# Attention and a routed FFN on one core: the attention result's transposes go from TensorE to a DMA

**Profile.** How to read it: one execution, slowest core, us unless ns; L and a number is a source line. 1 busy time by engine, 2 the same in 40 slices (tenths; PEclk the granted TensorE clock), 3 DMA queues, 4 the chain that set the end, 5 groups by cost and what they waited for, 6 DMA issues and landing times. The chain is left out here.

```text
span 1292.9 us, 53648 instructions
## 1 busy us (share of the span) xinstructions
PE 1150.3 (89%) x19576; PEld 978.4 (76%) x19576; DVE 911.5 (70%) x2515; ACT 712.0 (55%) x1419; POOL 939.8 (73%) x989
## 2 busy tenths in 40 slices
PE   4689999999999898999623899999999999999995
PEld 1477777888777777777413788888888888888884
DVE  3599999999999999999888544445544444445542
ACT  2377888988888888998533233333333333333331
POOL 3168999999999999999922376776666767666653
PEclk8599999999999999999655899999999999999998
DMA  8323343234333333333355587778687677887860
GB/s 226 78 69 83 95 136 114 89 107 120 104 105 110 108 107 113 102 117 98 103 166 136 119 138 130 135 134 138 127 141 134 133 133 137 133 138 132 137 108 1
DMA packets 201706, 153.09 MB, mean 118 GB/s; under 512 B 101658, under 2 KB 179570, under 8 KB 201330
## 3 DMA queue, kind: packets, MB, share of 16 engines
q0 software_dynamic: 32592, 56.75, 25.6%
q1 hardware_dynamic: 160770, 81.89, 24.3%
q10 hardware_dynamic: 8096, 11.01, 3.3%
HBM read 63.58 MB, written 44.04 MB: 83 GB/s over the span
## 5 line engine op out<-in xcount | busy, mean ns | idle before, releaser
L1302 PE MATMUL psum<-xT,xall 128*128 128x256 f16 x3408 | 386.0, 274 | 15.8 <-DMA xT<-grow 15.4
L1302 PEld LDWEIGHTS psum<-xT,xall 128*128 x3408 | 334.5, 98 | 56.0 <-issue 16.4
L1364 POOL DMA_INDIRECT out<-late,sidx x142 | 229.6, 1617 | 158.5 <-DVE late L1353 109.0
L1310 ACT ACTIVATE sg<-psum 128x512 f32<-128x512 f32 x142 | 84.6, 596 | 283.9 <-PE psum L1302 202.6
L1282 POOL DMA_INDIRECT grow<-moe_rows,gidx x142 | 153.7, 1082 | 86.9 <-DVE gidx L1154 44.0
L1315 DVE SCALAR_TENSOR_TENSOR late<-psum,sg 128x512 f32<-128x512 f32 x142 | 98.1, 691 | 167.9 <-ACT sg L1310 107.7
L1336 PE MATMUL psum<-w2s,hT 128*128 x1704 | 197.7, 273 | 2.4 <-DVE w2s L1390 2.1
L1336 PEld LDWEIGHTS psum<-w2s,hT 128*128 128x128 f16 x1704 | 166.6, 98 | 22.2 <-issue 2.9
L1326 DVE TENSOR_TENSOR hT<-late,hT 128x512 f16<-128x512 f32 x142 | 98.6, 695 | 98.8 <-ACT hT L1322 82.8
L1322 ACT ACTIVATE hT<-late 128x512 f16<-128x512 f32 x142 | 89.4, 630 | 112.3 <-DVE late L1315 100.9
L672 POOL TENSOR_TENSOR pT<-sc,pT 128x1024 f16<-128x1024 f32 x64 | 136.5, 2133 | 10.3 <-ACT pT L668 10.1
(11 more groups left out here) (263 smaller groups left out, 2286.8 us busy)
## 6 DMA issues: line engine op xcount, KB each, us to landing
stk<-qk SPq DMA_DIRECT2D x384, 64.0 KB, 2.8
moe_rows<-hrows SPq DMA_DIRECT2D x64, 256.0 KB, 3.7
out<-xall SPq DMA_DIRECT2D x64, 128.0 KB, 3.3
raw<-in_w ACTq DMA_DIRECT2D x26, 256.0 KB, 3.5
xall<-in_x ACTq DMA_DIRECT2D x16, 256.0 KB, 4.0
raw<-in_w SPq DMA_DIRECT2D x8, 512.0 KB, 8.7
xall<-in_x SPq DMA_DIRECT2D x8, 384.0 KB, 8.3
grow<-moe_rows,gidx POOLq DMA_INDIRECT x142
```

What stands on the lines that cost most here:

```text
L1302: i = k.e.matmul(bank[:, n * LONG:(n + 1) * LONG], w13s[:, bass.ds(ex_reg * (G * 4 * I) + ((2 * c + b_) * 2 * I + col), P)], xT[:, k.x, a, ...
L1310: done(k.e.activation(sg[:, half, :], bGate[half][:, :], ACT.Silu, scale=1.0 / W_SCALE), "sg")
L1364: k.e.indirect_dma_start(out_rows, bass.IndirectOffsetOnAxis(ap=sidx[:, n:n + 1], axis=0), yo[:, k.v, q, :], None, bounds_check=B * T - 1, ...
```

**Old kernel.**

| | us |
|---|---|
| time, median of 3 runs | 1295.41 (1291.19 to 1302.98) |
| the profiled execution's own time | 1294.72 |
| its span in the trace | 1292.9 |
| PE (TensorE) busy | 1150.3 (89%) |
| DVE (VectorE) busy | 911.5 (70%) |
| ACT (ScalarE) busy | 712.0 (55%) |
| POOL (GpSimd) busy | 939.8 (73%) |

**Computes.**

```python
A_mem = jnp.matmul(sq, M) / denom_q
A_dot = jnp.matmul(jax.nn.softmax(scores, axis=-1), v)
A_s = beta * A_mem + (1.0 - beta) * A_dot
...
out = out @ W_o.T                        # (8, 1024, 256) @ (256, 256)
x = x + ga * out
h = _layernorm(x, axis=-1) * (1 + cb) + sb
x = x + gb * _L0_ffn_ref(h, ...)         # router, top 2, gate/up, silu, down
```

**Change tried.** The four transposes and the ScalarE copy go. A DMA with transpose, issued on the SyncE queue after `stack_high` and before `store`, writes `aT` from `ah`; its completion is counted on a semaphore for each of the two buffers. `w_o` and every stage behind it run one round later. The PSUM bank that the transposes shared with `t1` no longer has to be freed for them.

```diff
+    s_aT = [sem(f"s_aT{b_}") for b_ in range(2)]
...
-        "AT": ((("h1T", -5), ("h1L", -5),),
-             (("aT", 1),)),
...
-        "T1": ((("aT", 6),),
-             (("h1T", 1), ("h1L", 1),)),
+        "T1": ((("h1T", 1), ("h1L", 1),),
+             ()),
...
+        def turned(self, back=0):
+            if self.t >= back:
+                self.e.wait_ge(s_aT[self.b], 16 * ((self.t - back) // 2 + 1))
...
     def a_high(k):
         k.wait("aadd")
-        k.wait("AT", 2)
+        k.turned(2)
...
-    def a_trans(k):
-        k.wait("ahi")
-        k.wait("alo")
-        k.wait_banks("AT")
-        for n in range(2 * G):
-            i = k.e.transpose(bkAh[:, n * P:(n + 1) * P],
-                              ah[:, k.b, :, :].rearrange("p a d -> p (a d)")[:, n * P:(n + 1) * P], idh[:, :])
-        done(i, "AT")
-    def a_act(k):
-        k.wait("AT")
-        k.wait("Wo", 2)
-        done(k.e.activation(aT[:, k.b, :, :, :].rearrange("p a c t -> p (a c t)"), bkAh[:, 0:2 * D], ACT.Copy), "aT")
+    def a_turn(k):
+        k.wait_apart(("alo",))
+        k.wait_apart(("Wo", 2))
+        k.e.dma_start_transpose(aT[:, k.b, :, :, :].rearrange("p a c t -> p (a c) t"),
+                                ah[:, k.b, :, :].rearrange("p a d -> p (a d)")).then_inc(s_aT[k.b], 16)
     def w_o(k):
-        k.wait("aT")
+        k.turned()
...
-        "sync": [(4, stack_low), (3, stack_high), (13, store)],
-        "tensor": [(2, mem_mm), (11, h2_trans), (3, max_trans), (2, proj_v), (1, proj_qk), (4, pv), (6, a_trans),
-                  (3, scores_by_key), (6, w_o), (0, t1), (2, scores), (3, update), (12, router)],
+        "sync": [(4, stack_low), (3, stack_high), (7, a_turn), (14, store)],
+        "tensor": [(2, mem_mm), (12, h2_trans), (3, max_trans), (2, proj_v), (1, proj_qk), (4, pv), (3, scores_by_key), (7, w_o), (0, t1), (2, scores), (3, update), (13, router)],
...
```

More of the change, by code:

```diff
@@ L404, in attention @@
     names = ("stats aggr eps pow nmr xn lna T1 h1T h1L pqk pv qkh exq rel vhi vlo qlo sig scr mx mTr mTh mTl "
-             "sT exp phi plo memm den rec mV mA vpr skt upm umul madd PV pdn rcp ado aadd ahi alo AT aT Wo "
+             "sT exp phi plo memm den rec mV mA vpr skt upm umul madd PV pdn rcp ado aadd ahi alo Wo "
              "gat res st2 ag2 ep2 pw2 nm2 xn2 l2a l2b hhi hlo h2Tr h2T rtr lg").split()
@@ L879, in attention @@
     program = {
-        "sync": [(4, stack_low), (3, stack_high), (13, store)],
-        "tensor": [(2, mem_mm), (11, h2_trans), (3, max_trans), (2, proj_v), (1, proj_qk), (4, pv), (6, a_trans),
-                  (3, scores_by_key), (6, w_o), (0, t1), (2, scores), (3, update), (12, router)],
+        "sync": [(4, stack_low), (3, stack_high), (7, a_turn), (14, store)],
+        "tensor": [(2, mem_mm), (12, h2_trans), (3, max_trans), (2, proj_v), (1, proj_qk), (4, pv), (3, scores_by_key), (7, w_o), (0, t1), (2, scores), (3, update), (13, router)],
         "vector": [(2, aggr), (9, mem_a), (9, mem_v), (0, stats), (9, v_rest), (9, v_new), (11, pv_den),
[L884 to L891, removed]
+                  (11, pv_scale), (11, pv_dve), (15, ln2_shift), (8, q_rest), (8, sigma), (14, resid),
+                  (9, row_max), (10, update_dve), (14, stats2), (7, h1t_rest), (8, mem_den), (9, max_rest),
+                  (14, aggr2), (8, mem_rec), (14, var_eps2)],
+        "scalar": [(6, qk_high), (6, qk_relu), (10, a_high), (0, var_eps), (6, qk_exp),
+                  (8, softmax_exp), (8, p_high), (5, h1t), (13, ln2_act), (18, logit_copy), (6, sk_act),
+                  (7, max_high), (14, rows_hi), (3, ln_act), (16, h2_act), (6, v_high)],
+        "gpsimd": [(12, p_rest), (8, ln_mult), (17, ln2_mult), (18, rows_lo), (16, ln2_scale), (12, update_add),
+                  (13, a_rest), (17, ln2_add), (3, ln_scale), (12, a_add), (15, res_add), (3, ln_shift)],
     }
```

**Estimate beforehand.** The prediction took VectorE to set the attention's pace, with the added SyncE issue delaying low stacks in output-storing rounds. It summed 1295 + 22 (storing rounds) + 3 (drain) - 8 (lighter engines) = 1312 us, 8 times in 10 between 1286 and 1350.

**Outcome.** Change in run time: +0.92%.

| | before | after |
|---|---|---|
| time, median (range), us | 1296.62 (1291.19 to 1302.98) | 1308.91 (1308.54 to 1309.49) |
| span of the profiled execution, us | 1292.9 | 1306.1 |

The kernel became slower: the ratio is 1.0092, with a 95% interval of 1.0057 to 1.0127, or about 12 us.

What follows compares the result with a forecast made beforehand.

Steps and rivals of the forecast that it cites:

- VectorE sets the pace: In the attention, VectorE is busy 96.6 of 100 us; closing its gaps could gain at most some 18 us.
- 8 us off: In the forecast sum, the gain of a few microseconds from lighter TensorE and ScalarE, entered as minus 8 us.
- the low stacks have 0.4 us of slack: In an output-storing round, the last low stack lands at about 318.4 and the next scores are due at about 318.8.
- a transposing issue is not in the trace: On the SyncE queue, the new issue's time was claimed to have no example, so it was bounded from stack issues.
- the choice of 1.5 us within bounds of 0.6 and 2.4: SyncE issue time taken as 1.5 us, between one stack issue (0.6 us) and four (2.4 us).
- 32 rounds store the output and pay: In the attention's output-storing rounds, scores slip: about 16 x 1.1 + 16 x 0.3 = 22 us, less where expert weights are split.
- the other rounds have 2 us more slack and pay nothing: Attention rounds without the output store have some 2 us more slack, so the added issue costs them nothing.
- the drain: At the end of the attention, a little longer after the change, by about 3 us.
- the latency of the transposing DMA is covered: In the attention, the output projection comes more than a round after the transposing DMA, so its latency costs nothing.
- slower by over 1%: Outcome for the whole kernel's time, given chance 0.53, against 0.32 for within 1% and 0.15 for faster by over 1%.

**Why the prediction was right, and where its steps were off.**

The main cause: the issue of a DMA with transpose holds the SyncE queue for 1.23 us, and it was placed ahead of the four low-stack DMAs of the next tile, which the score matmuls wait for. In the rounds that also issue two stores of the output (storing rounds) the queue had little slack, and these grew from 9.06 to 9.57 us in the mean; the other rounds stayed at 8.97 and 8.99. Over 24 rounds that is 12 us, about the whole measured difference (1296.62 to 1308.91 us, ratio 1.0092). What the change removes and what its later lags cost nearly cancel.

What shows it:
- With the kernel before and only its row store issued in three pieces (0.9 us more on the queue, same bytes, no transposing DMA) the time rose by 0.49% (0.19 to 0.79), and only the storing rounds grew, from 9.06 to 9.48 us.
- With the transposing DMA replaced by two small plain ones of the same issue time and 2 KB, the time stayed at 1306.45 us (ratio 1.0081).
- With the transposing DMA issued between the low and the high stacks, where the queue waits anyway, the time was 1299.55 us (ratio 1.0021) and the storing rounds took 9.14 us.
- With both the transposing DMA and the split row store it rose to 1340.82 us (ratio 1.0343).

The Trainium skill, in "DMA: Bandwidth & Descriptors", section "Issuing engines are not separate DMA queues", says that issuing from several engines saves only the sequencer's time to initiate a DMA, "which is usually small relative to the DMA itself". Here the issue of 1.23 us is a third of the 3.5 us from issue to landing; but the landing was hidden and the issue was not. The Trainium skill, in "Advanced Engine Details and Errata", section "X-Bar Transpose (TRN2)", says that transposing DMAs are as fast as regular ones. In this trace 128 KB transposed landed 3.5 us after the start of the issue in the median, and a plain store of `out` of 128 KB 2.9 us; the gap of 0.6 us is about that between the two issue times (1.23 and some 0.65 us), so the transfer itself was about as fast.

Point by point:
- That VectorE sets the pace and that removing 0.40 us of TensorE and 0.60 us of ScalarE per round brings little: right. With both gone and no DMA (the transposition left out of the computation) the ratio was 0.9971 (0.9939 to 1.0003), about 4 us at the middle. The forecast took 8 us off, which is twice the middle and just at the edge of the interval.
- That the low stacks have 0.4 us of slack in a storing round and that the issue eats it: right as a mechanism, and shown by a wait of 9.8 us in total of the scores for the stacks, where there had been 1.0 us in the same 400 us. The size was read from one round and was too small for the mean: the low stacks came 1.18 us later (2.46 to 3.64 us after the score) and the rounds grew by 0.51, so about 0.7 us was absorbed.
- That "a transposing issue is not in the trace": wrong. The experts of the kernel before issued 142 of them, at 1.27 us in the median, so the choice of 1.5 us within bounds of 0.6 and 2.4 was not needed; it measured 1.23.
- That 32 rounds store the output and pay, 16 of them 1.1 us and 16 of them 0.3 us, 22 us together: the mechanism was right, the size was not. After the change, of the last 8 of the 32 all but one fall where the attention drains and no more scores wait, so 24 or 25 rounds paid. Those of the first half paid 0.66 us (8.99 to 9.65) and those of the second, where VectorE also splits expert weights, 0.37 us (9.12 to 9.49). This is 12 us in place of 22, the term that was most off: too many rounds, an issue of 1.23 us taken as 1.5, and too little slack.
- That the other rounds have 2 us more slack and pay nothing: right for the change (8.97 to 8.99). In the kernel before, their low stacks started 1.6 us sooner after the score than in the storing rounds (0.87 against 2.46 us). But their slack was not far above what the change took: with the row store split as well, 0.9 us more on the queue, they grew by 0.39 us.
- That the drain, the end of the attention in which the pipeline empties, grows by about 3 us: right. With only the later stages moved by one round, and the TensorE transposes kept, the time rose by 0.29% (0.07 to 0.52), about 4 us, and the stretch from the last score to the last router matmul from 40.5 to 44.9 us.
- That the latency of the transposing DMA is covered: right. The output projection, over its whole run, waits for no DMA in the trace.

The forecast was 1312 us. With the measured terms the sum is 1297 + 12 + 4 - 4 = 1309. Two terms were too large in opposite directions, 10 us and 4 us, and the kernel before measured 2 us more than was taken; the time came out 3 us below the forecast. That it came so close is partly luck. It landed at 0.92%, on the near side of the 1% border, while "slower by over 1%" had been given the largest chance.

What stays open is how much of the loss came by way of TensorE's clock. In one round the score matmuls waited 1.74 us for a stack, the granted clock then read 0.50 (1.2 GHz), and 32 score matmuls took 1.06 us in place of 0.69. Of the 48 rounds compared, the mean granted clock was under 0.9 in none of the kernel before and in none with only the later stages moved; in 1 with the transposing DMA between the stacks and in 1 with transposes and copy gone; in 3 with the row store split; in 5 of the changed kernel; in 7 with the two small DMAs; and in 13 with the transposing DMA and the split store. The scores' waits for the stacks between 160 and 560 us rank the same way: 1.0 us before, 7.9 with the row store split, 9.8 in the changed kernel, 15.3 with the two small DMAs and 30.5 with both. The 4 storing rounds of the changed kernel that had it took 10.21 us, the other 20 took 9.45; if all of that were the clock's, it would be 4 x 0.76 = 3 of the 12 us. No run separates the two.

Also open: single rounds vary by 2 to 3 us within either trace, and why one storing round takes 10.08 us and the next 8.11 was not followed up. The kernel before also spreads over 12 us between runs, where the changed one stayed within 1 us over 4 runs of one series; no run explains that.

**What to carry to other kernels.**

Count the issue times on a DMA queue as on any other engine, though the profile does not count them as busy: here 1.23 us more on the SyncE queue, of which the storing rounds absorbed about 0.7, cost 0.5 us in each of them. Read such a slack from several rounds, as one round gave 0.4. Before putting a DMA on such a queue, find which issue behind it is the first whose landing someone waits for, and put the new one where the queue waits anyway. Moving work off engines that do not set the pace pays only if what replaces it goes to a place that does not set it either.

**What the runs showed of the hardware.**

A DMA with transpose of 128 x 512 fp16 within SBUF was issued in 1.23 us in the median (1.20 to 3.14 over 64) and landed after 3.5 us (2.4 to 5.7). Two plain DMAs of 1 KB each took 1.21 us to issue, so a small DMA saves no issue time over the 64 KB ones at 0.60 us. The queue's packets rose from 160770 to 195586, or 544 for each transposing DMA, and the median landing of the 64 KB stack DMAs, 2.8 us, did not change beside it.

TensorE's granted clock fell to 0.50 (1.2 GHz) after the engine had stood waiting for 1.74 us, at 270 us of the changed kernel's trace; it read 0.50 in the stretches from 270 to 276 us and 1.00 again from 278.
